# Round 0 of a set of experts: a new order of work on all four engines

### What does this kernel compute?

```python
# third part: k = v = ctx, q = layernorm(x); heads of 8 channels, 512 positions
kv  = einsum('bhil,bhjl->bijhl', k_, v_)            # all pairs of channels of a head
y   = irfft(rfft(kv, 2L) * rfft(ssm_kernel, 2L))[..., :L]
out = einsum('bijhl,bhil->bjhl', y + kv * D, q_)
x   = x + tanh(g_xattn[1]) * out
# fourth part, on layernorm(x), 4096 rows of tokens
gate = xf @ Wg + bg                                 # router logits, top 6 of 8, softmax
h    = silu(xf @ Wgate[n] + bgate) * (xf @ Wup[n] + bup)
x    = x + tanh(g_ffn[1]) * (sum_n w[n] * (h @ Wdown[n] + bdown[n]) + shared expert)
```

### What does the change do?

SPLIT, the units summed by GpSimd, becomes five units, (7, 9, 10, 13, 14) for (2, 6, 9, 13). The down weights 0 and 1 are loaded ahead of Toeplitz tile 1, and the up weights and the next rows ahead of tiles 2 and 3. All four engines get new lists for chunk 0. The remainder of pair tile 0 moves from VectorE to GpSimd and that of tile 13 the other way, and both helpers get a wait that keeps the remainders in order. TensorE does units 0 to 3 with no query turn between them, and puts six of the later turns behind unit 15. Lines of context are left out below.

```diff
@@ -1188,7 +1188,7 @@
...
-    SPLIT = (2, 6, 9, 13)
+    SPLIT = (7, 9, 10, 13, 14)
...
@@ -1302,14 +1302,14 @@
...
+        load_dn(0, 0)
+        load_dn(0, 1)
...
-        load_dn(0, 0)
-        load_t(0, 2)
-        load_dn(0, 1)
...
-        load_t(0, 3)
...
+        load_t(0, 2)
+        load_t(0, 3)
...
@@ -1463,6 +1463,7 @@
...
+            pool.wait_ge(kvlo_done, START + u)
...
@@ -1502,56 +1503,57 @@
...
-        pairs(0, 0)
-        first_pow(0)
-        pairs(0, 1)
...
+        pairs(0, 0)
+        first_pow(0)
+        pairs(0, 1)
+        cut_kv(0, 0)
...
-        first_pow(1)
...
+        first_pow(1)
+        pairs(0, 4)
...
-        pairs(0, 4)
...
-        add_terms(0, 2)
...
-        first_nat_pow(0)
...
-        add_terms(0, 6)
...
+        pairs(0, 12)
...
-        pairs(0, 12)
-        add_terms(0, 9)
-        first_nat_pow(1)
+        add_terms(0, 7)
...
-        cut_kv(0, 13)
...
+        add_terms(0, 9)
...
+        add_terms(0, 10)
...
+        first_nat_pow(0)
...
+        cut_dn(0, 0)
+        first_nat_pow(1)
+        add_terms(0, 14)
+        cut_gu(0, 0)
...
+        cut_gu(0, 1)
+        first_nat_pow(3)
...
-        cut_gu(0, 0)
+        cut_dn(0, 1)
...
-        first_nat_pow(3)
-        cut_dn(0, 0)
-        cut_gu(0, 1)
-        cut_dn(0, 1)
...
@@ -1882,50 +1884,52 @@
...
+        setup()
...
+        cut_dn(0, 0)
+        cut_kv(0, 0)
...
-        cut_kv(0, 0)
+        cut_kv(0, 1)
...
-        cut_kv(0, 1)
-        for j in range(1, TJ):
-            first_norm_x(j)
-        setup()
-        first_read_q(1)
...
+        cut_kv(0, 3)
+        keys(0, 1)
+        cut_kv(0, 4)
+        cut_kv(0, 5)
+        first_norm_x(1)
+        first_norm_x(2)
+        first_norm_x(3)
+        cut_kv(0, 6)
+        first_read_q(1)
+        cut_kv(0, 7)
+        keys(0, 2)
+        cut_t(0, 2)
+        cut_kv(0, 8)
+        cut_kv(0, 9)
...
-        cut_kv(0, 3)
+        cut_kv(0, 10)
+        keys(0, 3)
+        cut_kv(0, 11)
...
-        keys(0, 1)
-        for u in range(4, 7):
-            cut_kv(0, u)
-        cut_t(0, 2)
-        keys(0, 2)
-        cut_dn(0, 0)
-        cut_kv(0, 7)
-        cut_kv(0, 8)
-        first_norm_nat(0)
-        cut_kv(0, 9)
-        cut_kv(0, 10)
-        first_cut_xn(0)
-        cut_kv(0, 11)
-        keys(0, 3)
-        cut_t(0, 3)
...
-        first_norm_nat(1)
...
+        cut_t(0, 3)
+        cut_kv(0, 15)
+        keys(1, 0)
+        first_norm_nat(0)
+        cut_gu(0, 0)
+        cut_gu(0, 1)
+        first_cut_xn(0)
+        first_norm_nat(1)
...
-        cut_kv(0, 15)
-        cut_dn(0, 1)
-        keys(1, 0)
-        cut_kv(1, 0)
...
-        cut_gu(0, 0)
...
-        cut_gu(0, 1)
...
+        cut_kv(1, 0)
+        cut_dn(0, 1)
...
@@ -2286,6 +2290,8 @@
...
+            if q == 0:
+                dve.wait_ge(kvlo_done, START + u)
...
@@ -2442,67 +2448,66 @@
...
+        first_stats(0)
...
-        first_stats(0)
...
+        cut_t(0, 0)
...
-        cut_t(0, 0)
-        cut_kv(0, 0)
...
-        first_shift(1)
...
-        cut_t(0, 1)
-        setup()
...
+        cut_t(0, 1)
+        add_terms(0, 1)
+        first_shift(1)
...
-        add_terms(0, 1)
+        add_terms(0, 2)
...
+        multiply(0, 5)
+        add_terms(0, 5)
+        multiply(0, 6)
...
+        multiply(0, 7)
+        add_terms(0, 6)
+        multiply(0, 8)
+        add_terms(0, 8)
+        multiply(0, 9)
+        cut_kv(0, 13)
+        add_skip(0, 3)
...
+        cut_t(0, 3)
...
-        multiply(0, 5)
-        multiply(0, 6)
-        add_terms(0, 5)
-        first_nat_shift(0)
-        multiply(0, 7)
-        add_terms(0, 7)
-        add_skip(0, 3)
-        multiply(0, 8)
-        first_cut_xn(0)
-        add_terms(0, 8)
-        cut_t(0, 3)
-        first_add_x3(1)
-        first_nat_stats(1)
-        multiply(0, 9)
...
-        add_terms(0, 10)
-        first_nat_shift(1)
...
+        add_terms(0, 12)
+        first_add_x3(1)
+        first_nat_shift(0)
+        first_nat_stats(1)
+        multiply(0, 14)
+        first_add_x3(2)
+        multiply(0, 15)
+        first_nat_shift(1)
+        first_cut_xn(0)
+        first_nat_stats(2)
+        add_terms(0, 15)
+        first_nat_shift(2)
...
-        add_terms(0, 12)
-        first_add_x3(2)
-        first_nat_stats(2)
-        multiply(0, 14)
-        add_terms(0, 14)
-        first_nat_shift(2)
-        multiply(0, 15)
-        add_terms(0, 15)
-        first_cut_xn(2)
...
+        first_cut_xn(2)
...
+        setup()
...
@@ -3000,30 +3005,30 @@
...
+        unit(0, 2)
+        unit(0, 3)
...
-        unit(0, 2)
-        first_turn_q(2)
-        unit(0, 3)
-        first_turn_q(3)
...
+        first_turn_q(2)
+        unit(0, 7)
+        first_turn_q(3)
...
-        unit(0, 7)
...
-        first_turn_xn(0)
...
-        first_turn_x3(1)
...
+        first_turn_x3(1)
...
+        unit(0, 14)
+        unit(0, 15)
+        first_turn_x3(2)
+        first_turn_xn(0)
...
-        unit(0, 14)
-        first_turn_x3(2)
-        unit(0, 15)
+        first_turn_x3(3)
...
-        first_turn_x3(3)
...
```

### Where does the old version spend its time?

The page is one execution under the profiler, slowest core; times in us unless marked ns, Lnnn a source line. Parts: engine busy times, 40 slices in busy tenths (PEclk is TensorE's granted clock), DMA queues, the critical chain, the costliest instruction groups (busy, mean ns, idle before and its releaser), DMA issues.

```text
span 2020.3 us, 27306 instructions
## 1 busy us (share of the span) xinstructions
PE 1908.6 (94%) x9892; PEld 1553.9 (77%) x9922; DVE 1487.2 (74%) x2247; ACT 994.1 (49%) x1426; POOL 1021.3 (51%) x791
## 2 busy tenths in 40 slices
PE   6999769999997559999999999999999999999999
PEld 5888756666653558888888888888888888888887
DVE  5777569888885586976886886886886787688323
ACT  4447557776764225336336336435533533633532
POOL 1110144444431475665756666566565666675564
PEclk9999889999999669999999999999999999999999
DMA  5866415566646113324233243341432413421432
GB/s 203 314 240 230 177 48 136 148 162 172 150 110 135 57 36 116 95 90 150 73 108 129 84 130 97 98 136 58 152 110 69 157 63 120 146 76 59 142 100 68
DMA packets 170637, 249.72 MB, mean 124 GB/s; under 512 B 91880, under 2 KB 93288, under 8 KB 164232
## 3 DMA queue, kind: packets, MB, share of 16 engines
q1 hardware_dynamic: 170216, 247.88, 39.7%
q10 hardware_dynamic: 288, 0.10, 0.0%
HBM read 193.15 MB, written 33.69 MB: 112 GB/s over the span
## 4 chain that ended last, share of the span: by engine, by line
PE 63%; POOL 2%; issue 1%; DVE 1%; ACT 0%; DVEq 0%; POOLq 0%; ACTq 0%
PE e_ps_out L54 6%; PE e_ps_out L56 6%; PE e_ps_out L55 6%; PE e_ps_u L54 6%; PE e_ps_u L55 6%; PE e_ps_u L56 6%; PE e_ps_g L55 4%; PE e_ps_g L56 4%; PE e_ps_g L54 4%; PE e_ps_m L54 4%; PE e_ps_m L56 4%; PE e_ps_m L55 4%; PE e_ps_m L2898 1%; PE e_ps_m L2970 1%; PE e_ps_m L2959 1%
## 5 line engine op out<-in xcount | busy, mean ns | idle before, releaser
L1437 POOL TENSOR_TENSOR e_gu_lo<-e_gu_raw,e_gu_hi 128x1024 fp32r<-128x1024 f32 (+1 forms) x128 | 278.3, 2177 | 182.9 <-ACT e_gu_hi L1756 182.4
L2326 DVE TENSOR_REDUCE e_x3T<-e_zp 128x128 f32<-128x1024 f32 x124 | 257.0, 2073 | 1.2
L1442 POOL TENSOR_TENSOR e_dn_lo<-e_dn_raw,e_dn_hi 128x512 fp32r<-128x512 f32 x128 | 179.5, 1403 | 96.8 <-ACT e_dn_hi L1762 95.9
L1449 POOL TENSOR_TENSOR gate_held<-e_sg,e_wb 128x512 f32<-128x512 f32 x96 | 137.3, 1430 | 129.3 <-ACT e_sg L1770 88.8
L54 PE MATMUL e_ps_u<-e_xn_hi,e_gu_hi 128*128 128x512 f32 x512 | 201.8, 394 | 0.0
L54 PE MATMUL e_ps_out<-e_dn_hi,e_hd_hi 128*128 128x512 f32 x512 | 201.7, 394 | 0.0
L55 PE MATMUL e_ps_u<-e_xn_lo,e_gu_hi 128*128 128x512 f32 x512 | 199.8, 390 | 0.0
L56 PE MATMUL e_ps_u<-e_xn_hi,e_gu_lo 128*128 128x512 f32 x512 | 199.7, 390 | 0.0
L55 PE MATMUL e_ps_out<-e_dn_lo,e_hd_hi 128*128 128x512 f32 x512 | 199.5, 390 | 0.0
L56 PE MATMUL e_ps_out<-e_dn_hi,e_hd_lo 128*128 128x512 f32 x512 | 199.5, 390 | 0.0
L2242 DVE TENSOR_TENSOR e_hd_lo<-gate_held,e_hd_hi 128x512 fp32r<-128x512 f32 x128 | 148.5, 1161 | 67.2 <-ACT e_hd_hi L1786 66.9
(11 more groups left out here) (338 smaller groups left out, 5007.2 us busy)
## 6 DMA issues: line engine op xcount, KB each, us to landing
e_gu_raw<-in_mgu SPq DMA_DIRECT2D x96, 512.0 KB, 3.8
e_dn_raw<-in_md SPq DMA_DIRECT2D x128, 256.0 KB, 2.9
e_wb<-wts SPq DMA_DIRECT2D x8, 1536.0 KB, 7.7
c<-in_ctxT SPq DMA_DIRECT2D x8, 1024.0 KB, 7.2
raw_w<-in_w1T SPq DMA_DIRECT2D x8, 1024.0 KB, 4.8
x_held<-in_w2T SPq DMA_DIRECT2D x8, 1024.0 KB, 7.4
gates<-gate_held SPq DMA_DIRECT2D x8, 1024.0 KB, 5.5
vals<-o SPq DMA_DIRECT2D x8, 1024.0 KB, 5.1
```

Of the source, the lines that this page charges most:

```text
L1437: nc.gpsimd.tensor_tensor(gu_lo[:, s % 2, a], gu_raw[:, s % 2, a], f32(gu_hi[:, s % 2, a]), ALU.subtract).then_inc(gulo_done, 1)
L1442: nc.gpsimd.tensor_tensor(dn_lo[:, s % 2], dn_raw[:, s % 2], f32(dn_hi[:, s % 2]), ALU.subtract).then_inc(dnlo_done, 1)
L1449: nc.gpsimd.tensor_tensor(sgw[:], sg[:], wb[:, (s - SHARED) // 2], ALU.mult).then_inc(sgw_done, 1)
L2326: nc.vector.tensor_reduce(x3T[:, lb, hh * P:(hh + 1) * P].rearrange("p (b n) -> p b n", b=B), zv(5, (1, 8), (21, 8)), AX.X, ALU.add).then_ ...
```

### How long did it take before?

| | |
|---|---|
| median of 3 runs | 2023.9 us (2020.83 to 7173.05) |
| profiled execution | 2022.18 us, span 2020.3 us, mean granted clock 0.972 |
| busy over the span | TensorE 94%, VectorE 74%, GpSimd 51%, ScalarE 49% |

### What happened to the run time?

The kernel now needs 1.2% less time.

The changed kernel takes 1996.16 us (median, 1995.1 to 1998.71), against 2022.41 us before in the same comparison: a ratio of 0.9875, 95% interval 0.9855 to 0.9894, or 25 us (21 to 29). Ratios leave out slow runs, here the one of 7173.05 us before. The profiled execution took 1996.98 us, its span is 1995.2 us, the mean granted clock 0.98.

The account below looks back on a forecast made before the run. TensorE at the low clock was the bound: 64 us from 657, plus 12 us of waits, ends the last unit near 733; a 17 us tail puts logits near 750, 8 us earlier: 2022 - 8 = 2014 us, range 2007 to 2023.

Parts of the forecast that it names:

- where the time would go: First round of convolution units, between attention and experts, some 100 us: what it saves should reach the end nearly whole.
- the waits for q: ScalarE's copies of q, ahead of the next pair-tile cut, wait 6.59 and 6.98 us for a TensorE turn.
- the longer tail: Last unit to first logits matmul: 17 us instead of 12.2, from more turns, normalizations and weight cuts behind the last unit.
- The step that failed: Convolution units: TensorE at the low clock bounds them, 240 matmuls at 0.24 us, 64 us with six turns.
- 12 us of waits: Convolution units: estimated waits left on TensorE, taking the last unit's end from 721 to near 733 us.
- GpSimd has room: Early in the convolution units: GpSimd is busy only 4.12 us of 20, so it can take more work.
- the gaps counted as removed: TensorE in the convolution units: the new order removes about two gaps of 3 us and one of 6.
- One sum less for VectorE: Convolution units: the new order removes one reduce of 2 us from VectorE.
- The feared opposite: Units 9, 10, 13, 14: VectorE waits for GpSimd's sums in the shared buffer; with a 5 us longer tail, 2027 us.

### Why was the prediction wrong?

**Main cause.** In the old order ScalarE read q ahead of cutting the next pair tile, and q needed a turn by TensorE that stood behind a whole unit. So each of units 2 to 4 waited for a chain through TensorE, ScalarE and GpSimd (3.0, 3.0 and 5.8 us of idle time on TensorE). TensorE, idle between a third and over a half of the time from 660 to 700 us, had a granted clock of 0.59 and 0.67, so it ran mostly at 1.2 GHz, with 0.24 us from the start of one matmul to the next in its own links of that chain, and not 0.13 us. With the query turns moved and nothing else, the kernel before took 2007.59 us (16 us less); with only these turns put back into the kernel after it took 2016.96 us (17 us more, by the ratios). The whole change gave 25 us. The waits ahead of units 2, 3 and 4 in TensorE's timeline before:

```profile
668.03 0.61 PE L54 MATMUL e_ps_out<-e_kv_hi,e_t_hi 128*128 128x288 f32 x1 [3.01 <-POOL e_kv_lo L1466]
...
676.58 0.40 PE L54 MATMUL e_ps_m<-e_kv_hi,e_t_hi 128*128 128x288 f32 x1 [3.02 <-POOL e_kv_lo L1466]
...
687.80 0.61 PE L54 MATMUL e_ps_out<-e_gu_hi,e_hd_hi 128*128 128x288 f32 x1 [5.81 <-POOL e_gu_lo L1466]
```

**The time of the units, split.** From the first matmul of unit 0 to the end of the last of unit 15 TensorE took 86.6 us before and 54.7 us after. The idle times that its two timelines show add up to 32.5 and 13.6 us, and the rest, its own work with the turns in between, is 54.1 and 41.1 us. So 19 of the 32 us are waits, and 13 are faster work, of which 2 us are three turns that moved behind unit 15.

Predicted were 2014 us with a range of 2007 to 2023 us; 1996.16 us were measured.

**Right: where the time would go.** The stage between attention and the experts was to be the place, with the waits for q named as its cause, and what it saved was to reach the end nearly whole. The logits came 26 us earlier and the execution ended 25 us earlier.

**Nearly right: the longer tail, from a mixed pair of marks.** I put the time from the last unit to the logits at 17 us instead of 12.2 us, 5 us more, for the turns and norms moved behind the last unit. The 12.2 us count from 745.9 us, which I took for the end of the last unit; it is the start of VectorE's multiply of unit 15, and TensorE's last matmul of it started at 743.38 us. Counted from the last matmul on both sides the tail was 14.7 us before and is 18.7 us after (713.40 to 732.13), 4 us longer.

**The step that failed: the clock was taken as given.** The sum held TensorE to 240 matmuls at 0.24 us and six turns, 64 us, as the new bound, and with 12 us of waits let the last unit end at 733 us. It ended at 713.7. The waits came out near this (13.6 us measured), though the 12 us were an estimate with no row behind them, so that is in part luck; the term that failed is the work, 41.1 us and not 64. The 0.24 us is the rate of the lower clock, 1.2 GHz. It held only in a part even of the kernel before, where about half of the matmuls followed each other at it and the rest 0.13 us apart, 54.1 us of work in all. After the change about a fifth do: the granted clock is 0.97 from 660 to 680 us and 0.91 from 680 to 700 us, against 0.59 and 0.67 in the same stretches before. All 240 matmuls at 0.13 us would take 31 us and not 58 us. The kernel before with its waits filled by 282 useless turns, all its dependences kept, shows that the clock had a price of its own: TensorE's granted clock was 0.98 to 1.00 from 660 to 740 us, and from the first query turn to the logits the kernel took 90.8 us and not 102.4. The Trainium skill, TensorE: Matmul & The Clock Gate, section "What's actually happening", says that a hardware block sets this clock by how busy TensorE has recently been. These rows agree: the granted clock was low where TensorE waited long, and 0.98 to 1.00 with the waits filled. The section "Wait — 56ns, not 53.3ns?" gives back-to-back starts as columns over 1.2 GHz when the array is slow. For 288 columns that makes an estimated 240 ns, and the trace has 0.24 us.

**What bounded it instead.** Not TensorE but VectorE and GpSimd. Both are busy over 97% of the time from 660 to 680 us. I had written that GpSimd has room, as it was busy 4.12 us of 20 there; after the change it has none. The chain that ended last, followed back, stays on GpSimd from 655 to 702 us and only then passes to VectorE:

```profile
698.26 1.97 POOL e_wb L1476
700.30 1.45 POOL e_wb L1478
701.83 0.46 POOL e_x3T L1480
...
702.92 0.28 DVE e_wb L2318
```

VectorE has hardly any idle time beside it. Its timeline of the kernel after shows the multiplies of one unit (four rows), its sum, and the start of the next:

```profile
677.64 0.69 DVE L2317 TENSOR_TENSOR e_zp<-e_ps_out,e_qe 128x512 f32<-128x512 f32 x1
678.25 0.28 DVE L2318 TENSOR_TENSOR e_zp<-e_ps_out,e_qe 128x128 f32<-128x128 f32 x1
678.45 0.55 DVE L2319 TENSOR_TENSOR e_zp<-e_ps_out,e_qe 128x384 f32<-128x384 f32 x1
678.91 0.30 DVE L2321 TENSOR_TENSOR e_zp<-e_ps_out,e_qe 128x144 f32<-128x144 f32 x1
679.24 2.10 DVE L2332 TENSOR_REDUCE e_x3T<-e_zp 128x128 f32<-128x1024 f32 x1
681.38 0.69 DVE L2317 TENSOR_TENSOR e_zp<-e_ps_out,e_qe 128x512 f32<-128x512 f32 x1
```

It starts one unit every 3.7 us (677.64, 681.38), and an average unit of 15 matmuls takes TensorE 2.0 us at the high clock (15 x 0.13). At the low one it would be 3.6 us (15 x 0.24) and the turns beside, no faster than VectorE.

**Too small: the gaps counted as removed.** I counted two gaps of 3 us and one of 6, those ahead of units 2, 3 and 4. TensorE's waits fell by 19 us. There was a second chain, which I did not price: VectorE's add of the first row block stood ahead of the multiply of unit 5 and waited for a turn behind unit 6; this multiply started at 703.73 us, 14 us after that of unit 4. With only the turns, adds and norms of the row blocks moved, the stretch from the first query turn to the logits was 8.1 us shorter in its trace, 94.3 us (the median of the whole kernel hardly moved, ratio 0.999), and with query and row turns moved together the kernel took 2003.52 us and this stretch 80.0 us.

**The choice of units for GpSimd.** One sum less for VectorE, 2 us, was all I gave it. The kernel after with the old four units (2, 6, 9, 13) took 2007.55 us, 9 us more by the ratios: the sum of unit 2 takes GpSimd 3.9 us when it should make the pair tiles of units 6 and 7, and unit 6 then waits 5.5 us and not 1.6. But a part of that is a new list that does not fit the old choice. The feared opposite, that VectorE waits for GpSimd's shared buffer at units 9, 10, 13 and 14, shows as one wait of VectorE of 0.5 us, at unit 10.

**Open.** Between both turns moved and the whole change lie 4 us by the ratios, less than the two intervals can tell apart; in the two traces the stretch from the first query turn to the logits is 6.1 us and the span 5.0 us shorter after the whole change. What is real of it belongs to the choice of units, the order of the loads and the exchanged remainders; these were not measured one by one. How much of GpSimd's and how much of VectorE's load holds the new order back was not tested either.

### What carries over to other kernels?

In a stage where TensorE waits often, do not price its work at the rate seen there: look at the granted clock first, and count the gaps and much of the work at the high clock if the change closes the gaps; then ask which other engine is the new bound. In a list written by hand, an instruction whose input needs a round trip through another engine belongs behind everything that this other engine needs in order to start; here ScalarE's read of q, put too early, held all four engines.

### What did the runs show that I had not expected?

Work whose result is thrown away made the kernel faster. With 282 extra turns of 128 columns in its waits, TensorE had a granted clock of 0.98 from 660 to 680 us and 1.00 from 680 to 740 us, and the kernel before took 2013.94 us instead of 2021.14 us (ratio 0.9953, interval 0.9936 to 0.997), although the fill ahead of the first query turn had delayed that turn by 6.4 us.
